# Experts' stage: down adapter one step later, a block's output behind the fourth step's products, mixed copies last in a step

## The diff under test

On TensorE the down adapter's products of a step are issued three steps behind instead of two, and a block's output stands behind the up and gate products of the fourth step instead of ahead of them. The chain of z (mask on VectorE, sum on GpSimd, the two splits) is placed one step later on each engine. On ScalarE and VectorE the splits of the mixed values go to the end of a step, and VectorE's evacuation of the output goes between the two gate products.

```diff
--- before.py
+++ after.py
@@ -1356,11 +1356,6 @@
 
             def step(n, h, k):
                 c = n * HT + h
-                if h == 4 and live(n - 1, NBLK):
-
-                    if live(n, NBLK):
-                        pe.wait_ge(amf_done, 4 * (n + 1))
-                    output(n - 1, 1 - k)
                 if h == 5 and live(n + 1, NBLK):
                     a_x(n + 1, 1 - k)
                 hid = slice(h * P, (h + 1) * P)
@@ -1378,6 +1373,11 @@
                         last = three_passes(pe, out[:], b_h[:, hid], b_l[:, hid],
                                             am_h[k][:, a, :], am_l[k][:, a, :], False, True)
                     last.then_inc(ug0_done, 1)
+                if h == 4 and live(n - 1, NBLK):
+
+                    if live(n, NBLK):
+                        pe.wait_ge(amf_done, 4 * (n + 1))
+                    output(n - 1, 1 - k)
                 if live(c - 1, STEPS):
 
                     hh = (h - 1) % HT
@@ -1389,14 +1389,14 @@
                         last = three_passes(pe, out[:], b_h[:, prev], b_l[:, prev],
                                             am_h[kk][:, a, :], am_l[kk][:, a, :], False, True, True)
                     last.then_inc(ug1_done, 1)
-                if live(c - 2, STEPS):
-                    hh = (h - 2) % HT
-                    nn = n if h >= 2 else n - 1
+                if live(c - 3, STEPS):
+                    hh = (h - 3) % HT
+                    nn = n if h >= 3 else n - 1
                     if hh == 0:
 
                         at_least(pe, zp_done, 2 * nn)
                     for r in range(2):
-                        pe.wait_ge(chl_done, 2 * (c - 2) + r + 1)
+                        pe.wait_ge(chl_done, 2 * (c - 3) + r + 1)
                         last = three_passes(pe, ps_d[r][:], da_h[:, hh, :], da_l[:, hh, :],
                                             ch_h[r][hh % 2][:], ch_l[r][hh % 2][:], hh == 0, hh == HT - 1)
                     last.then_inc(da_done, 1)
@@ -1422,7 +1422,7 @@
                         act.wait_ge(chf_done, 2 * (c - 2) + r + 1)
                         at_least(act, da_done, c - 3)
                         act.activation(ch_h[r][j][:], ch_f[r][j][:], ACT.Copy).then_inc(chh_done, 1)
-                if h == 3 and live(n - 1, NBLK):
+                if h == 4 and live(n - 1, NBLK):
                     act.wait_ge(zf_done, n)
                     at_least(act, fin_done, 2 * (n - 1))
                     act.activation(z_h[:], z_f[0][:], ACT.Copy).then_inc(zh_done, 1)
@@ -1430,13 +1430,6 @@
                     split_am(n + 1, 1 - k, (0, 1))
                 if h == 0 and live(n, NBLK):
                     split_am(n, k, (2, 3))
-                if live(c - 4, STEPS):
-                    hh = (h - 4) % HT
-                    nn = n if h >= 4 else n - 1
-
-                    act.wait_ge(mixf_done, c - 3)
-                    at_least(act, fin_done, 2 * nn)
-                    act.activation(mix_h[:, hh, :], mix_f[mix_slot(h, k)][:], ACT.Copy).then_inc(mixh_done, 1)
                 if live(c, STEPS):
 
                     act.wait_ge(ug0_done, c + 1)
@@ -1446,6 +1439,13 @@
                 if live(c - 1, STEPS):
                     act.wait_ge(ug1_done, c)
                     act.activation(ch_f[1][1 - j][:], ps_u[1 - j][:], ACT.Silu).then_inc(s1_done, 1)
+                if live(c - 4, STEPS):
+                    hh = (h - 4) % HT
+                    nn = n if h >= 4 else n - 1
+
+                    act.wait_ge(mixf_done, c - 3)
+                    at_least(act, fin_done, 2 * nn)
+                    act.activation(mix_h[:, hh, :], mix_f[mix_slot(h, k)][:], ACT.Copy).then_inc(mixh_done, 1)
 
             split_am(0, 0, (0, 1))
             walk(act, step)
@@ -1461,7 +1461,7 @@
 
             def step(n, h, k):
                 c = n * HT + h
-                if h == 2 and live(n - 1, NBLK):
+                if h == 3 and live(n - 1, NBLK):
 
                     pool.wait_ge(zp_done, 2 * n)
                     pool.tensor_tensor(z_f[0][:], z_f[0][:], z_f[1][:], ALU.add).then_inc(zf_done, 1)
@@ -1510,13 +1510,26 @@
                         v.wait_ge(chh_done, 2 * (c - 2) + r + 1)
                         v.tensor_tensor(ch_l[r][j][:], ch_f[r][j][:], f32(ch_h[r][j][:]), ALU.subtract
                                         ).then_inc(chl_done, 1)
-                if h == 2 and live(n - 1, NBLK):
+                if h == 3 and live(n - 1, NBLK):
                     m, kk = n - 1, 1 - k
                     v.wait_ge(da_done, HT * n)
                     at_least(v, zl_done, m)
                     for r in range(2):
                         v.scalar_tensor_tensor(z_f[r][:], ps_d[r][:], LORA_ALPHA, msk[kk][:, r, :], ALU.mult, ALU.mult
                                                ).then_inc(zp_done, 1)
+                if h == 5 and live(n + 1, NBLK):
+
+                    v.wait_ge(msk_in[1 - k], 16 * (n + 1 - (1 - k)) + 32)
+                    masked_ax(n + 1, 1 - k, (0, 1))
+                if h == 0 and live(n, NBLK):
+                    v.wait_ge(mdif_done, n + 1)
+                    masked_ax(n, k, (2, 3))
+                if h == 4 and live(n - 1, NBLK):
+                    v.wait_ge(zh_done, n)
+                    v.tensor_tensor(z_l[:], z_f[0][:], f32(z_h[:]), ALU.subtract).then_inc(zl_done, 1)
+                if live(c, STEPS):
+                    v.wait_ge(s0_done, c + 1)
+                    v.tensor_tensor(ch_f[0][j][:], ps_g[j][:], ch_f[0][j][:], ALU.mult).then_inc(p0_done, 1)
                 if h == 4 and live(n - 1, NBLK):
                     m, kk = n - 1, 1 - k
                     v.wait_ge(x1_in[kk], 8 * (m - kk) + 16)
@@ -1525,28 +1538,15 @@
                         two = xo[kk][:, 2 * b:2 * b + 2, :]
                         v.tensor_tensor(two, ps_a[b][:].rearrange("p (q d) -> p q d", q=2), two, ALU.add
                                         ).then_inc(fin_evac, 1)
-                if h == 5 and live(n + 1, NBLK):
-
-                    v.wait_ge(msk_in[1 - k], 16 * (n + 1 - (1 - k)) + 32)
-                    masked_ax(n + 1, 1 - k, (0, 1))
-                if h == 0 and live(n, NBLK):
-                    v.wait_ge(mdif_done, n + 1)
-                    masked_ax(n, k, (2, 3))
-                if h == 3 and live(n - 1, NBLK):
-                    v.wait_ge(zh_done, n)
-                    v.tensor_tensor(z_l[:], z_f[0][:], f32(z_h[:]), ALU.subtract).then_inc(zl_done, 1)
+                if live(c - 1, STEPS):
+                    v.wait_ge(s1_done, c)
+                    v.tensor_tensor(ch_f[1][1 - j][:], ps_g[1 - j][:], ch_f[1][1 - j][:], ALU.mult
+                                    ).then_inc(p1_done, 1)
                 if live(c - 4, STEPS):
                     hh = (h - 4) % HT
                     v.wait_ge(mixh_done, c - 3)
                     v.tensor_tensor(mix_l[:, hh, :], mix_f[mix_slot(h, k)][:], f32(mix_h[:, hh, :]), ALU.subtract
                                     ).then_inc(mixl_done, 1)
-                if live(c, STEPS):
-                    v.wait_ge(s0_done, c + 1)
-                    v.tensor_tensor(ch_f[0][j][:], ps_g[j][:], ch_f[0][j][:], ALU.mult).then_inc(p0_done, 1)
-                if live(c - 1, STEPS):
-                    v.wait_ge(s1_done, c)
-                    v.tensor_tensor(ch_f[1][1 - j][:], ps_g[1 - j][:], ch_f[1][1 - j][:], ALU.mult
-                                    ).then_inc(p1_done, 1)
 
             v.wait_ge(msk_in[0], 32)
             masked_ax(0, 0, (0, 1))
```

## The program it belongs to

```python
...
for e in range(NUM_EXPERTS):                      # 8 experts, 2 chosen
    c = jnp.sum(jnp.where(sf == e, wf, 0.0), axis=1)
    lo_up = LORA_ALPHA * (xt @ up_A[e].T @ up_B[e].T)
    lo_gate = LORA_ALPHA * (xt @ gate_A[e].T @ gate_B[e].T)
    h_e = jax.nn.silu(base_up + lo_up) * (base_gate + lo_gate)
    ch = c[:, None] * h_e
    mixed_h = mixed_h + ch
    lora_down = lora_down + LORA_ALPHA * (ch @ down_A[e].T @ down_B[e].T)
out = mixed_h @ w_down.T + lora_down
...
```

## The kernel as it stood

| | |
|---|---|
| time, median of 3 runs | 2098.65 us (2098.51 to 2100.74) |
| profiled execution: time / span | 2096.27 us / 2094.5 us |
| mean granted TensorE clock | 0.965 of full |
| PE busy | 1936.9 us, 92% |
| PEld busy | 1719.2 us, 82% |
| VectorE busy | 1504.5 us, 72% |
| ScalarE busy | 1080.5 us, 52% |
| GpSimd busy | 1213.4 us, 58% |

### Profiler output for the unedited kernel

The page is one execution under the profiler, slowest core; times in us unless marked ns, Lnnn a source line. Parts: engine busy times, 40 slices in busy tenths (PEclk is TensorE's granted clock), DMA queues, the critical chain, the costliest instruction groups (busy, mean ns, idle before and its releaser), DMA issues. The chain is left out here.

```text
span 2094.5 us, 33996 instructions
## 1 busy us (share of the span) xinstructions
PE 1936.9 (92%) x11814; PEld 1719.2 (82%) x11814; DVE 1504.5 (72%) x2468; ACT 1080.5 (52%) x1881; POOL 1213.4 (58%) x1730
## 2 busy tenths in 40 slices
PE   3774999999999999999999999999886799999997
PEld 3763998998999999989999999898784688888886
DVE  6994777777777778778778778777457456666663
ACT  3664556556556566556556556555434233333332
POOL 2553666666666666666666666664434455555553
PEclk9886999999999999999999999999997899999998
DMA  3336433423434424334334434430746321112200
GB/s 103 129 122 170 94 64 86 104 63 77 100 65 79 99 63 82 97 63 83 94 66 84 93 67 84 72 68 16 194 138 231 107 61 61 51 56 60 55 21 21
DMA packets 137989, 180.25 MB, mean 86 GB/s; under 512 B 43216, under 2 KB 83312, under 8 KB 137840
## 3 DMA queue, kind: packets, MB, share of 16 engines
q1 hardware_dynamic: 137840, 178.34, 34.4%
HBM read 135.54 MB, written 42.76 MB: 85 GB/s over the span
## 5 line engine op out<-in xcount | busy, mean ns | idle before, releaser
L602 POOL TENSOR_SCALAR mix_dec<-mix_cum,c_cumT 128x256 f32<-128x256 f32 (+1 forms) x1024 | 416.2, 426 | 415.7 <-DVE mix_ps_c L744 407.1
L736 DVE TENSOR_TENSOR mix_bc<-mix_ps_p,mix_bc 128x512 fp32r<-128x512 f32 x512 | 346.9, 687 | 198.5 <-ACT mix_bc L699 123.9
L706 ACT ACTIVATE mix_m_h<-mix_ps_c 128x384 fp32r<-128x384 f32 x512 | 248.8, 492 | 417.6 <-DVE mix_ps_c L744 403.0
L71 PE MATMUL mix_ps_p<-m_xh,mix_w_h 128*128 128x512 f32 x1024 | 413.2, 403 | 13.8 <-DVE mix_w_l L713 10.5
L72 PE MATMUL mix_ps_p<-m_xl,mix_w_h 128*128 128x512 f32 x1024 | 400.8, 391 | 0.0
L73 PE MATMUL mix_ps_p<-m_xh,mix_w_l 128*128 128x512 f32 x1024 | 400.3, 391 | 0.0
L608 POOL TENSOR_TENSOR mix_dec<-mix_dec,mix_mask 128x512 f32<-128x512 f32 x256 | 330.4, 1291 | 21.3
L744 DVE TENSOR_TENSOR mix_ps_c<-mix_ps_c,mix_dec 128x384 f32<-128x384 f32 x512 | 286.5, 565 | 53.5 <-PE mix_ps_c L73 35.5
L72 PE MATMUL mix_ps_c<-mix_bc 128*128 128x256 f32 (+1 forms) x1024 | 286.1, 279 | 0.0
L71 PE MATMUL mix_ps_c<-mix_bc 128*128 128x256 f32 (+1 forms) x1024 | 283.9, 277 | 0.6 <-DVE mix_m_l L753 0.6
L73 PE MATMUL mix_ps_c<-mix_bc 128*128 128x256 f32 (+1 forms) x1024 | 283.6, 277 | 0.0
(11 more groups left out here) (239 smaller groups left out, 3933.3 us busy)
## 6 DMA issues: line engine op xcount, KB each, us to landing
mix_cum<-cum_scratch SPq DMA_DIRECT2D x64, 1024.0 KB, 9.1
vT_scratch<-e_vs SPq DMA_DIRECT2D x16, 512.0 KB, 3.2
val_scratch<-e_vtok SPq DMA_DIRECT2D x16, 512.0 KB, 2.7
mix_w_raw<-w_bc SPq DMA_DIRECT2D x32, 256.0 KB, 4.5
mix_vst<-val_scratch SPq DMA_DIRECT2D x128, 64.0 KB, 6.9
mix_vT<-vT_scratch SPq DMA_DIRECT2D x64, 128.0 KB, 2.8
y_scratch<-mix_yst SPq DMA_DIRECT2D x64, 128.0 KB, 2.5
out_yb<-y_scratch SPq DMA_DIRECT2D x64, 128.0 KB, 3.0
```

The costliest lines, as they stand in the source:

```text
L71: pe.matmul(out, wh, xh, start=start, stop=False, skip_group_check=skip)
L602: last = pool.tensor_scalar(dec[t % 3][:, s, c * SEQ:c * SEQ + w], cum[i % 3][:, j, s * SEQ + c * P:(s + 1) * SEQ], ncumT[:, tile, g * GH ...
L706: act.activation(m_h[(t - 1) % 2][:, s, :], ps_c[:, s, 0:LW], ACT.Copy).then_inc(mh_done, 1)
L736: v.tensor_tensor(bc[t % 2][:, 1, b, :], ps_p[(2 * t + b) % PB][:], f32(bc[t % 2][:, 0, b, :]), ALU.subtract).then_inc(bl_done, 1)
```

## On the chip

Change in run time: +0.22%.

The changed kernel takes 2101.14 us (median of 20 runs, 2096.27 to 2107.58), the kernel before 2096.72 us in 20 runs; the ratio is 1.0022, with a 95% interval of 1.0013 to 1.0031. It is slower by 4.4 us. The profiled execution took 2102.09 us, its span is 2100.3 us.

What follows compares the result with a forecast made beforehand. TensorE was taken to bound the experts' stage: 7 x (2.1 - 0.58 - 0.28) = 8.7 us, less 1.8 in the tail, less 1 to 2 for smaller gaps, gives about +5.4 us, 2104 us, range 2094 to 2110.

Steps and rivals of the forecast that it cites:

- The wait for z: Ahead of each block's output, behind the fourth step's products: TensorE would wait about 2.1 us for z's low part.
- the mixed copy: Ahead of a block's output: TensorE's 0.58 us gap a block, from the late last mixed low copy, would go.
- the SiLU: In the blocks: the wait for the up SiLU, 1.7 us in six blocks or 0.28 each, should go.
- smaller gaps: In the experts' stage: other small gaps between products would give back 1 to 2 us in all.
- The tail: At the stage's end: mixed copies of 1.76 and 0.68 us leave the path, GpSimd's queue returns perhaps 0.5: about 1.8 us gained.

## Afterwards

### Why the prediction was right

**The main cause.** The change moved the chain of z by a whole step, 6.80 us, but the output that needs it by only the 18 products of the fourth step, 4.08 us. Before, z's low part had ended 6.67 us into its step, only 0.13 us ahead of the output's place. So TensorE, which bounds this stage, now waits for z's low part ahead of each output: 1.6 to 1.7 us in six blocks and 2.74 us in the seventh. With z's two splits put first in their queues in that step, and nothing else altered, the wait vanished and the kernel took 2087.82 us instead of 2101.14 (0.9951 of the kernel before instead of 1.0022); with the adapter and z put back one step and the output left in its new place it took 2089.19 us (0.9967). Both are 0.3 to 0.5% faster than the kernel before the change: its other two parts are together worth about 9 us in the stage, and the late z turned them into a loss.

**The wait for z (forecast 2.1 us a block).** The forecast took z's low part to end about 6.2 us into the fourth step: 6.67 us as in the step before the change, less half a microsecond for a gate product that now comes earlier. Its two parts, the start and the length of that copy, both came out otherwise. The copy of z's low part started 4.87 to 4.96 us into its step, where it had started at 4.89 before, so the half microsecond did not come. And it ended 5.55 to 5.64 us into the step in the first six blocks and 6.67 us in the seventh, as its length changed: 0.68 us in the six and 1.74 in the seventh, against 1.78 before. The forecast lies between by luck. In the first six GpSimd stood idle when that copy started, as its next operation waited for a mask load; in the seventh there is no next block's mask, and GpSimd's product had already started. GpSimd after the change in the sixth block, with the wait for the load; in the fifth, where its operation began just behind VectorE's copy; and in the seventh, where it began ahead of it:

```profile
1992.34 1.29 POOL L1459 TENSOR_TENSOR ffn_mdif<-ffn_msk 128x512 f32<-128x512 f32 x1 [2.18 <-DMA ffn_msk<-hot_scratch]
...
1934.75 0.68 DVE L1529 TENSOR_TENSOR ffn_z_l<-ffn_z_f,ffn_z_h 128x512 fp32r<-128x512 f32 x1
1934.90 1.67 POOL L1459 TENSOR_TENSOR ffn_mdif<-ffn_msk 128x512 f32<-128x512 f32 x1 [0.62 <-DMA ffn_msk<-hot_scratch]
...
2046.01 1.70 POOL L1478 TENSOR_TENSOR ffn_ch_f<-ffn_ch_f,ffn_wbc 128x512 f32<-128x512 f32 x1
2046.52 1.74 DVE L1529 TENSOR_TENSOR ffn_z_l<-ffn_z_f,ffn_z_h 128x512 fp32r<-128x512 f32 x1
```

In the seventh block VectorE's copy started at 2046.52 and ended 0.55 us after GpSimd's product, which ran to 2047.71. In the fifth VectorE's copy came first and kept its 0.68 us, and GpSimd's operation took 1.67 us instead of 1.29. So the one that came second took longer: VectorE's copy by 1.06 us, GpSimd's operation by 0.38. The Trainium skill, in "SBUF — State Buffer", section "SBUF: two separate sides", says that a VectorE operation with two inputs from SBUF and a GpSimd operation that reads SBUF take a port pair in turns, whole instruction by whole instruction; the two blocks here agree with it. The load itself is late because it may only overwrite the masks once z has read them (in the code it waits on `zp_done`), and that reading moved a step.

**The gaps that go (forecast 0.58 us for the mixed copy, 0.28 for the SiLU, a block).** The first went wholly: no wait for the mixed copy is left in the blocks. The second went from the matmuls' view, while the weight loads' view still shows 3.1 us in six blocks where 4.2 stood before, so by that view it gave about 0.2. A period grew by 55.88 - 55.23 = 0.65 us in five blocks; the forecast's terms make 2.1 - 0.58 - 0.28, less 0.14 to 0.29 of smaller gaps, about 1.0. With the measured wait of 1.63 us and 0.2 for the SiLU they make 0.85, so smaller gaps gave about 0.2 a block. One of them can be named: before, the down adapter's products waited for the mask of z, 0.9 us in all from 1690 to 2030 us, and that row is gone from the matmuls' view after.

**The tail (forecast 1.8 us).** It gained 0.59 us, a third of the forecast. Up to the start of the last gate product it gained 1.3 us, as forecast (1.76 less 0.5). But behind that product a mixed copy of 1.17 us now stands ahead of the last step's two low copies, which run beside GpSimd and take 3.22 us for the pair where they took 0.68 and 1.20 before: z's low part ended 11.26 us after the gate product's start instead of 10.44. The copy that stood between z's low part and the output did leave, which brought 0.5 us, but the output then took 12.10 us from its first product to the last evacuation instead of 11.68, as TensorE stayed at its lower clock for longer (from 2.4 to 5.2 us into the output the granted clock was 0.71 instead of 0.90).

**The seventh block (not forecast).** Its period grew by 3.16 us: the longer wait, and 1.3 us because its output ran at a lower clock (below).

**The sum.** The errors nearly cancel. Six waits 0.4 to 0.5 us shorter than forecast (2.7 us), and smaller gaps that, by difference, were worth about 2.5 us instead of 1 to 2, stand against a seventh wait 0.64 us longer, 1.3 us of clock, 1.2 us of missing tail gain and about 0.6 us of SiLU wait that stayed. That the forecast of +5.4 us met a stage that grew by 5.32 us is in part luck; that the kernel got slower, and by the wait for z, is not.

### What to carry to other kernels

When a producer chain is moved a step later, compare its move with that of its consumer, in microseconds from the same rows: here 6.80 against 4.08 us, with only 0.13 us to spare before, decided the sign. If the chain must be late, look where it stands in each in-order queue: putting one short operation ahead of two that have slack, in two queues, brought 0.6%. Busy time that grows on an engine with slack need not cost anything: VectorE's 44 us more stayed in both fast kernels (1550.1 and 1557.4 us against 1504.5) and cost them nothing that showed.

### What the runs showed of the hardware

TensorE's clock fell after the one long wait within the blocks. In the seventh block, after a wait of 2.57 us, its products ran at the lower of its two levels (in the third stretch the full clock returns; columns: stretch, length, busy us and instructions of PE, PEld, VectorE, ScalarE, GpSimd, granted clock, DMA share, GB/s):

```profile
2036.00:2048.40 12.40, 9.84 (x43) 7.64 (x42) 11.65 (x11) 4.74 (x8) 9.73 (x7) 0.98 0.00 1
2048.40:2051.00 2.60, 2.59 (x12) 2.60 (x13) 0.46 (x1) 0.00 (x0) 0.00 (x0) 0.50 0.00 0
2051.00:2054.00 3.00, 3.00 (x26) 3.00 (x26) 0.00 (x0) 0.00 (x0) 0.00 (x0) 0.94 0.00 0
```

A clock of 0.50 is 1.2 GHz; the products of the output started 0.21 us apart instead of 0.12, and from the output's first product to the last evacuation 11.64 us went by instead of 10.34 in the block before. The six waits of 1.53 us or less were followed by no such fall (the granted clock is 1.00 from 1705 to 1760, from 1755 to 1975 and from 1991 to 2002 us). In the kernel with the mixed copies back the wait in that place was 2.43 us, the output started at 2051.34, and from 2052 to 2056 us the clock was 0.59; with z's splits first there was no wait and it stayed at 1.00. So here the wait of 2.57 us cost half as much again as it lasted.
